# Earlier second-slice units and lifts, late gates in other memory, and residual additions moved from VectorE to accumulating transfers

## What was changed

Five parts. (1) In the first two slices of a batch the units of the second slice begin at a step of `BEGIN` and take up to three matmuls a step until they have caught up, in place of running a fixed lag behind; all end at step 16. (2) Lifts of the next batch begin in the first unit after that, more evictions of the batch before are set between the evictions of lifts, and the row statistics are taken sooner. (3) The gates of slices 13 to 15 lie in the memory of sqt, ffst2 and aT, no longer in that of ffst and w_t; the wait for 12 finished ternary halves goes, and the ternary stream runs with two buffers in place of four, one `tern` a v eviction and four after the last of slice 12. (4) The additions of the last four cv slices (12) and of the f8 units (45 of 48) to x4 are done by POOL's accumulating transfers of 128x342 floats out of tmp and dif. (5) The statistics and z3 of normalisations 7 to 10 come later and one piece at a time.

```diff
-LAG = ((0, 0, 1, 7, 9, 11), (0, 0, 0, 0, 1, 3), (0, 0, 0, 0, 1, 3))
+BEGIN = ((0, 0, 1, 7, 8, 10), (0, 0, 0, 0, 1, 3), (0, 0, 0, 0, 1, 3))
...
-    gates = at("gates", [128, 18, XP], F32, RS)
+    gates = [s_t[:, i, :] for i in range(3)] + [r_t[:, i, :] for i in range(3)]
+    gate4 = at("gate4", [128, 4, XP], F32, o_)
+    gate12 = at("gate12", [128, 12, XP], F32, o_)
+    late = [gate12[:, i, :] for i in range(12)] + [gate4[:, i, :] for i in range(4)] + gates[:2]
...
+    def f8_tile(i):
+        return (dif if i % 4 < 2 else tmp)[:, i % 2, :]
+    DIRECT = [16 * 2 + s for s in range(SL - 3, SL)]
+    MATH_AT = {(2, 0): 7, (12, 0): 8, (6, 1): 9, (5, 2): 10}
+    Z3_AT = {(4, 0): (7, 0), (6, 0): (7, 1), (8, 0): (7, 2), (10, 0): (7, 3),
+             (13, 0): (8, 0), (15, 0): (8, 1), (1, 1): (8, 2), (3, 1): (8, 3),
+             (9, 1): (9, 0), (11, 1): (9, 1), (13, 1): (9, 2), (15, 1): (9, 3),
+             (7, 2): (10, 0), (9, 2): (10, 1), (11, 2): (10, 2), (13, 2): (10, 3)}
...
+            e.dma_start(out=x4c(b, s)[:, 1 + lo:343], in_=tmp[:, CVS.index(("cv", s, b)) % 2, lo:W],
+                        accum_op=ALU.add).then_inc(s_ca[n % 2], 16)
...
+            if n not in DIRECT:
+                e.wait_ge(s_ea, EV[("f8", s, b)])
+                e.dma_start(out=x4c(b, s)[:, 1 + lo:343], in_=f8_tile(n)[:, lo:W],
+                            accum_op=ALU.add).then_inc(s_fa[n % 4], 16)
...
-            for step in range(CH + max(LAG[b])):
-                c = step + (8 if b else 6)
+            for step in range(CH):
+                c = step + (11 if b else 6)
...
+                    if step >= begin:
+                        unit_part(w, s, b, range(min(3 * (step - begin), step),
+                                                 min(3 * (step - begin) + 3, step + 1)))
...
-                    if b < 2 and j >= 2:
-                        lift(b + 1, 2 * j + h - 4)
+                    if b < 2 and 2 * j + h:
+                        lift(b + 1, 2 * j + h - 1)
...
-            if key == ("cr", SL - TAIL + 1, 2):
+            if key == ("f8", 1, 0):
                 ln_stats(7)
-            if key == ("f8", 3, 0):
+            if key == ("f8", 11, 0):
                 ln_stats(8)
-            if key == ("f8", 3, 1):
+            if key == ("f8", 4, 1):
                 ln_stats(9)
...
-                    e.wait_ge(s_tern, FF1)
-                    for i in range(2):
-                        e.wait_ge(s_wts[i], 16 * FF1 // 2)
...
-                if b and c == 3:
-                    evict("r", 3, b - 1)
-                if b and c == 5:
-                    evict("k", 3, b - 1)
+                if b and c in (2, 4, 6, 8):
+                    evict("rk"[c // 2 % 2 - 1], 2 + c // 6, b - 1)
```

More of the change, by code:

```diff
@@ L23 @@
 FIRST = 3
-LAG = ((0, 0, 1, 7, 9, 11), (0, 0, 0, 0, 1, 3), (0, 0, 0, 0, 1, 3))
 ABS = 5
+BEGIN = ((0, 0, 1, 7, 8, 10), (0, 0, 0, 0, 1, 3), (0, 0, 0, 0, 1, 3))
 TAIL = 4
-FF1 = 12
 LAST = 13
@@ L216, in build_program @@
     rstd = at("rstd", [128, 3, 3], F32, o_); o_ += 64
+    warm = at("warm", [128, 1], F32, o_); o_ += 32
     gm = at("gm", [128, CH], F32, o_); o_ += 64
@@ L258, in build_program @@
     s_ar = sem("s_ar")
+    s_fa = [sem(f"s_fa{i}") for i in range(4)]
+    s_ca = [sem(f"s_ca{i}") for i in range(2)]
     s_rl = sem("s_rl")
@@ L273, in tern_buffer @@
     def tern_buffer(t):
-        return t % 4 if t < FF1 else t % 2
+        return t % 2
     def tern_landed(t):
-        if t < FF1:
-            return 16 * (8 + t // 4 + 1)
-        return 16 * (8 + FF1 // 4 + (t - FF1) // 2 + 1)
+        return 16 * (8 + t // 2 + 1)
     def row(b, t):
@@ L288, in r_gate @@
         if s < LAST:
-            return gates[:, 3 + TRIPLES.index((s, b)) % 3, :]
-        return gates[:, 6 + 3 * (s - LAST) + b, :]
+            return gates[3 + TRIPLES.index((s, b)) % 3]
+        return late[3 * (s - LAST) + b]
     def k_gate(s, b):
         if s < LAST:
-            return gates[:, TRIPLES.index((s, b)) % 3, :]
-        return gates[:, (15 + 3 * (s - LAST) + b) % 18, :]
+            return gates[TRIPLES.index((s, b)) % 3]
+        return late[9 + 3 * (s - LAST) + b]
     def bank(key):
@@ L320, in ln_cols, with wait_f8, wait_cv @@
         return 1 + lo_of("o" if n < 6 else "f8", b), 343
+    def f8_tile(i):
[3 more added lines that the diff above has]
+    Z3_AT = {(4, 0): (7, 0), (6, 0): (7, 1), (8, 0): (7, 2), (10, 0): (7, 3),
[3 rows of a table added]
+    def wait_f8(e, s, b):
+        i = 16 * b + s
+        if i in DIRECT:
+            e.wait_ge(s_x5, DIRECT.index(i) + 1)
+        else:
+            e.wait_ge(s_fa[i % 4], 16 * (i // 4 + 1))
+    def wait_cv(e, s, b):
+        if s < SL - TAIL:
+            e.wait_ge(s_ed, EV[("cv", s, b)])
+        else:
+            i = TAIL * b + s - SL + TAIL
+            e.wait_ge(s_ca[i % 2], 16 * (i // 2 + 1))
     CVS = [key for key in ORDER if key[0] == "cv"]
@@ L354, in tern_load @@
         def tern_load(t):
[L355 to L360, removed]
+            if t >= 2:
+                e.wait_ge(s_tern, t - 1)
             j = tern_buffer(t)
@@ L368, in tern_store @@
                         ).then_inc(s_wts[t % 2], 16)
-        for t in range(4):
+        for t in range(2):
             tern_load(t)
[L372 to L378, removed]
+        for t in range(32):
             tern_store(t)
@@ L501, in pool_prog @@
                     i += 1
-        while i < len(LOADS):
+        while LOADS[i] != ("f8", 1):
             if i in ADD_AT:
@@ L507, in pool_prog @@
             i += 1
+        for n, (s, b) in enumerate((s, b) for b in range(3) for s in range(SL - TAIL, SL)):
+            lo = lo_of("cv", b)
+            while i < len(LOADS) and FREE_AT[i] <= U[("cr", s, b)]:
+                load(i)
+                i += 1
+            e.wait_ge(s_ed, EV[("cv", s, b)])
+            e.dma_start(out=x4c(b, s)[:, 1 + lo:343], in_=tmp[:, CVS.index(("cv", s, b)) % 2, lo:W],
+                        accum_op=ALU.add).then_inc(s_ca[n % 2], 16)
+        while i < len(LOADS):
+            load(i)
+            i += 1
+        for n in range(48):
+            b, s = n // 16, n % 16
+            lo = lo_of("f8", b)
+            if n not in DIRECT:
+                e.wait_ge(s_ea, EV[("f8", s, b)])
+                e.dma_start(out=x4c(b, s)[:, 1 + lo:343], in_=f8_tile(n)[:, lo:W],
+                            accum_op=ALU.add).then_inc(s_fa[n % 4], 16)
     def tensor_prog(e):
@@ L595, in tensor_prog @@
         for b in range(3):
-            for step in range(CH + max(LAG[b])):
-                c = step + (8 if b else 6)
+            for step in range(CH):
+                c = step + (11 if b else 6)
                 if c < CH:
                     lift(b, c)
-                for (w, s), lag in zip([(w, s) for s in range(2) for w in "rkv"], LAG[b]):
-                    k = step - lag
-                    if k == 0:
+                for (w, s), begin in zip([(w, s) for s in range(2) for w in "rkv"], BEGIN[b]):
+                    if step == begin:
                         unit_begin(w, s, b)
-                    if 0 <= k < CH:
-                        unit_part(w, s, b, [k])
+                    if step >= begin:
+                        unit_part(w, s, b, range(min(3 * (step - begin), step),
+                                                 min(3 * (step - begin) + 3, step + 1)))
             for j, (w, s) in enumerate((w, s) for s in range(2, HEAD) for w in "rkv"):
@@ L705, in evict @@
                     e.wait_ge(s_abs, 32)
-                    e.wait_ge(s_tern, FF1)
-                    for i in range(2):
-                        e.wait_ge(s_wts[i], 16 * FF1 // 2)
                     e.wait_ge(s_mixv, 48)
-                elif w == "k" and (s, b) == (LAST + 1, 0):
+                elif w == "k" and (s, b) == (LAST + 2, 1):
                     e.wait_ge(s_ed, EV[("v", LAST - 1, 2)])
@@ L719, in evict @@
                 if i >= 4:
-                    e.wait_ge(s_x5, i - 3)
-                e.activation(aT[:, i % 4, lo:W], bank(key)[:, lo:W], AF.Identity,
+                    wait_f8(e, (i - 4) % 16, (i - 4) // 16)
+                elif i >= 2:
+                    for j in range(2):
+                        e.wait_ge(s_ca[j], 16 * 3 * TAIL // 2)
+                e.activation(f8_tile(i)[:, lo:W], bank(key)[:, lo:W], AF.Identity,
                              bias=vec[:, V_FB, s:s + 1], scale=scale_t[:, 0:1]).then_inc(s_ea, 1)
@@ L753, in square @@
             if last[0] == "f8":
-                e.wait_ge(s_x5, 16 * last[2] + last[1] + 1)
+                wait_f8(e, last[1] - 1, last[2])
+                wait_f8(e, last[1], last[2])
+            elif last[0] == "cv":
+                wait_cv(e, last[1] - 1, last[2])
+                wait_cv(e, last[1], last[2])
             else:
@@ L781, in x3 @@
             e.activation(Xh[:, b, k, lo:W], x4c(b, k)[:, 1 + lo:343], AF.Copy).then_inc(s_x3b, 1)
+        e.wait_ge(s_ones, 1)
```

(80 more changed lines are left out.)

## The program it belongs to

```python
h = _layernorm(x, ln1_g, ln1_b); hp = _shift(h)
xr = tm_mu_r * h + (1.0 - tm_mu_r) * hp          # xk, xv alike
r = jax.nn.sigmoid(jnp.einsum('btc,dc->btd', xr, tm_Wr))
...
ek = jnp.exp(tm_u + k); wkv = ek * v / (ek + 1e-08)
x = x + jnp.einsum('btc,dc->btd', r * wkv, tm_Wout)
h2 = _layernorm(x, ln2_g, ln2_b)                 # xr2, xk2 mixed alike
...
k2 = jnp.square(jax.nn.relu(jnp.einsum('btc,dc->btd', xk2, cm_Wk)))
x = x + r2 * jnp.einsum('btc,dc->btd', k2, cm_Wv)
...
x = _layernorm(x0 + x)
scale = jnp.mean(jnp.abs(weight))
w_t = jnp.clip(jnp.round(weight / (scale + EPS)), -1.0, 1.0)
x = _layernorm(x + jnp.einsum('bsi,oi->bso', x, w_t * scale) + bias)
```

## Baseline

| what | before |
|---|---|
| median of 3 runs (lowest, highest) | 1067.19 us (1066.63, 1070.8) |
| the profiled execution: time, span of its slowest core | 1068.82 us, 1067.3 us |
| PE busy | 947.5 us, 89% |
| DVE busy, ACT busy, POOL busy | 590.6, 362.5, 177.1 us |
| accumulating transfers x4b<-x1s (POOL's queue) | 6 of 688.0 KB, median 13.8 us to landing |
| PE busy, tenths, 40 slices of 26.7 us | 1696889999999879989998899999999997799980 |
| granted PE clock, tenths | 9899889999999989999999999999999998899995 |

### Its profile

One profiled execution on the slowest core, in us unless ns is written; L12 is line 12 of the kernel. 1 busy time (PEld: TensorE's weight loads), 2 busy tenths in 40 slices (PEclk: granted clock), 3 DMA queues, 4 the chain that ended last, 5 costly groups with the idle time before them and its releaser, 6 DMA issues.

```text
span 1067.3 us, 18584 instructions; the slowest of 8 cores (1059.6 to 1067.3 us)
## 1 busy us (share of the span) xinstructions
PE 947.5 (89%) x6326; PEld 630.9 (59%) x6326; DVE 590.6 (55%) x862; ACT 362.5 (34%) x660; POOL 177.1 (17%) x253
## 2 busy tenths in 40 slices
PE   1696889999999879989998899999999997799980
PEld 1464666666666546656665566666666664566650
DVE  4978761111113612356898866143544647787896
ACT  3857321344420011112425564211111123565431
POOL 2623330000000002000135534301101100000000
PEclk9899889999999989999999999999999998899995
DMA  8980137999966849993797028999998902100122
GB/s 184 215 196 1 21 42 118 210 243 220 257 157 145 200 90 175 194 244 151 144 208 134 2 75 188 196 223 223 222 215 197 188 19 79 60 1 28 81 102 110
DMA packets 41708, 153.68 MB, mean 144 GB/s; under 512 B 4624, under 2 KB 8848, under 8 KB 40848
## 3 DMA queue, kind: packets, MB, share of 16 engines
q0 software_dynamic: 19008, 71.38, 39.0%
q1 hardware_dynamic: 17424, 55.75, 17.5%
q10 hardware_dynamic: 5184, 25.36, 7.1%
HBM read 190.09 MB, written 21.10 MB: 198 GB/s over the span
## 4 chain that ended last, share of the span: by engine, by line
PE 60%; DVE 15%; DMA 11%; issue 8%; ACT 3%; DVEq 1%; POOL 1%; SPq 0%; ACTq 0%; POOLq 0%
PE ps L582 58%; DVE M L964 5%; DMA ffst<-wt_ffn 4%; DMA wsl<-wt_o 3%; DMA wts<-w_t 2%; DVE X L915 1%; DVE x4b L915 1%; DMA rows<-xr 1%; DVE S L1006 1%; DVE S L1003 1%; DVE x4a L915 1%; ACT aT L774 1%; DVE w_t L989 1%; PE ps L529 1%; PE ps L532 1%
## 5 line engine op out<-in xcount | busy, mean ns | idle before, releaser
L582 PE MATMUL ps<-M,wsl 128*128 128x342 bf16 (+1 forms) x2304 | 354.2, 313 | 29.1 <-DVE mb L976 14.4
L582 PEld LDWEIGHTS ps<-M,wsl 128*128 128x128 bf16 x2304 | 228.3, 99 | 143.2 <-issue 34.7
L582 PE MATMUL ps<-mb,wsl 128*128 128x342 bf16 (+2 forms) x1536 | 226.8, 310 | 9.3 <-DVE mb L1059 5.1
L582 PE MATMUL ps<-Xh,wsl 128*128 128x342 bf16 (+1 forms) x1536 | 223.4, 308 | 0.0
L582 PEld LDWEIGHTS ps<-mb,wsl 128*128 128x128 bf16 x1536 | 149.6, 98 | 86.8 <-issue 11.8
L582 PEld LDWEIGHTS ps<-Xh,wsl 128*128 128x128 bf16 x1536 | 149.6, 97 | 74.1 <-issue 0.8
L974 DVE TENSOR_TENSOR tmp<-ps,gates 128x342 f32<-128x342 f32 (+1 forms) x48 | 24.6, 513 | 202.4 <-PE ps L582 166.7
L582 PE MATMUL ps<-Xh,w 128*128 128x342 bf16 (+1 forms) x768 | 112.8, 310 | 0.0
L964 DVE SCALAR_TENSOR_TENSOR M<-dif,vec,aT 128x342 bf16<-128x342 f32 (+1 forms) x144 | 90.1, 697 | 18.1 <-POOL dif L444 18.1
L582 PEld LDWEIGHTS ps<-Xh,w 128*128 128x128 fp8e4 x768 | 75.6, 98 | 37.5 <-issue 1.0
L1069 DVE TENSOR_TENSOR tmp<-ps,r_t 128x342 f32<-128x342 f32 (+1 forms) x48 | 24.5, 511 | 100.6 <-PE ps L582 100.6
(11 more groups left out here) (101 smaller groups left out, 771.3 us busy)
## 6 DMA issues: line engine op xcount, KB each, us to landing
ffst<-wt_ffn SPq DMA_DIRECT2D x64, 512.0 KB, 11.5
X<-xB ACTq DMA_DIRECT2D x12, 688.0 KB, 13.5
x1s<-X ACTq DMA_DIRECT2D x12, 688.0 KB, 10.3
wsl<-wt_r POOLq DMA_DIRECT2D x16, 512.0 KB, 9.5
wsl<-wt_k POOLq DMA_DIRECT2D x16, 512.0 KB, 12.2
wsl<-wt_v POOLq DMA_DIRECT2D x16, 512.0 KB, 10.7
wsl<-wt_o POOLq DMA_DIRECT2D x16, 512.0 KB, 19.9
wsl<-wt_ck POOLq DMA_DIRECT2D x16, 512.0 KB, 17.8
```

The lines of the kernel that those rows point to most:

```text
L582: mm = e.matmul(bank(key)[:, lo:W], lhs[:, k, :], rhs, start=(k == 0), stop=(k == CH - 1))
```

## On the chip

Run time went up by 0.96%.

The kernel after took 1078.19 us (median of 4 runs, 1077.92 to 1079.47), the kernel before 1068.99 us beside it (median of 4 runs); the ratio is 1.0096 with a 95% interval of 1.0067 to 1.0124. The change made the kernel slower by 0.96%. One of the four runs of before, at 1193 us, was in the chip's slower state; such runs, here and in the experiments, count in the medians but not in the ratios.

A forecast was written before the change was run, and what follows sets the result against it. PE was taken to bound the kernel, busy for 947.5 of 1067.3 us, so only its waits could be won. The terms 10 + 11 + 12 - 3 = 30 us gave 1037 us, with a range of 1023 to 1054 us.

The forecast's parts named there:

- Start: At the kernel's start, units that catch up and earlier lifts would cut PE's waits and let DVE mix sooner: 10 us gained.
- The wait for lifts: At the start, PE's 11.4 us of waiting for lifts to be evicted, named among the waits to be won.
- Ternary halves: In the r and k units, w_t stores and slice 13's gate wait leave the chain, banks come free sooner: 11 us gained.
- End, additions off VectorE: At the end, PE's 15.6 us wait for late folded sums shrinks as 57 additions leave VectorE and normalisations spread: 12 us gained.
- 3 us for statistics and tiles that come late: Set against the gains: normalisation 6's statistics hang on a transfer, and a few tiles may come free late: 3 us lost.
- the tail behind it: After PE's last unit, 25 us with VectorE's final normalisation and the store, claimed to stay as it was.
- The rival that I named: In f8 units, slow accumulating transfers hold tiles: 4.5 us per four units, 54 us, ending near 1090 us; unlikely (slower: 0.06).
- The two parts that I priced for the first half: Start and Ternary halves, priced at 10 us and 11 us gained.

## Looking back

### Why the prediction was wrong

The prediction was 1037 us, range 1023 to 1054; measured were 1078.19 us.

**Start: right in size, the source in part.** I expected 10 us from second-slice units that catch up and from earlier lifts. The last lift began at 129.4 us in place of 141.9, and by 150 us PE had done 680 matmuls in place of 621, at 0.145 us each 8.5 us of work more. The wait for lifts that I named as a source stayed (11.4 to 13.1 us); the gain came through the waits for v evictions and gates, 12.2 us before 150 us in the kernel before and 3.7 us after.

**Ternary halves: right in kind, too small.** I expected 11 us from gates that lie in other memory and no longer wait for stored ternary weights. The r, k, v units ended 25.9 us sooner, 8.5 of it from the start, so 17.4 us came here. PE ran 704 matmuls without a break where it had waited, at a granted clock of 1.00 in place of 0.95 between 300 and 400 us, and two buffers were enough.

**The units between (o and ck): not foreseen.** They took 4.1 us longer. 3.2 us of it are PE being busy longer, at a granted clock of 0.97 in place of 0.99; why is open.

**End, additions off VectorE: the step that failed.** I counted 12 us gained, because PE waits for sums that VectorE folds late and 57 additions would leave VectorE for transfers that add into their destination; against that I set 3 us for statistics and tiles that come late. The cr and cv units did become 10.6 us shorter (234.2 to 223.6 us from first to last matmul), 7.7 us of it a wait for sums that is gone. But the f8 stage (the units of the ternary layer) became 32.9 us longer, and the tail behind it, which I said would stay, 8.6 us (its wait for the last sums was 17.7 us in place of 8.2): together 41.5 us against the 3 that I had set. (The tail was also misread: before the change it was 30.3 us, not 25.) I followed the transfer from VectorE's side and from the tile's side, and not from that of its next reader: ScalarE's square for the variance. ScalarE took its instructions in order, and the square of a pair of units stands right behind the pair's evictions. Before, it waited there for VectorE's additions, 2.5 us at a time, 58.4 of 125.0 us, and PE hardly waited; now for an issue by POOL and a landing, 4.2 us at a time, 97.2 of 157.9 us, and no later bank was evicted meanwhile. ScalarE turned out a pair of units in 6.6 us (5.2 before) where PE needs 4.64 us. This is the main cause of the outcome, and it is shown: with nothing changed but the squares moved one pair (two units) later, the kernel took 1026.7 us, 51.5 us less; with the f8 additions put back on VectorE alone it took 1048.6 us; the f8 transfers alone, put into the kernel before, made it about 36 us slower. The Trainium skill's "Perfetto Trace Analysis", section "Tensor Engine Instruction (MATMUL, LD_WEIGHTS)", states the rule: "ACT/DVE/GPSIMD are strict FIFO". The trace agrees: no eviction passed a waiting square.

**The rival that I named: wrong.** I feared tiles that stay taken for more than four units (9.3 us), if a transfer of 175 KB took the 13.8 us of one of 688 KB, and priced it at 1090 us. The transfers took about 3 us from issue to landing, and with the squares moved the stage took 119.2 us on the same four tiles, PE waiting for 1.6 us of them. The Trainium skill's "DMA: Bandwidth & Descriptors", section "Anatomy of one DMA — SWDGE (gpsimd) path", gives 2.0 us plus the bytes over 436 GB/s, an estimate of 2.4 us for 175,104 bytes. The medians here, 2.9 to 3.9 us for accumulating transfers of 170 to 171 KB, lie somewhat above it, and the measurement decides.

**The sum.** The two parts that I priced for the first half were worth 25.9 us against 21. With the squares two units later the kernel was 10 us below my forecast, so moving the additions was sound (12 to 14 us gained in that order), and the place of the squares in one engine's order undid it. My expectation that the f8 additions put back on VectorE would give 1028 to 1038 us was 10 us short too. Moving the squares in that kernel as well gained 7.7 us, so their place costs something even with VectorE's additions; but its f8 stage was then still 129.3 us, longer than the 125.0 of the kernel before with its squares unmoved. The rest comes from something else in the change, the later statistics, pieces of the normalisations or casts of the next batch's input, or the other tiles (PE waited 5.3 us for casts with the additions back, none before); how it divides was not tried.

### What to carry to other kernels

When work is moved from an engine to a transfer, look for every instruction that reads its result and at where that instruction stands in its own engine's order: here a wait of 4.2 us before each square made the stage 157.9 us long right behind the producer, and 119.2 us with one more pair of independent work between. Judge such a change together with that placement: here the same transfers were worth +29.6 us in one order and -14.2 us in the other. And an engine that is busy a third of the time (ScalarE, 33%) can be the limit of a stage; what it waits for tells so, not its share. Its idle time before the change was no reserve either: 58.4 of 125.0 us were waits inside its order, and 38.8 us more of them lengthened the stage by 32.9 us.

### What the runs showed of the hardware

An accumulating transfer of 170 to 171 KB from SBUF to SBUF on POOL's queue landed 2.9 to 3.9 us after its issue (medians), and POOL spent 0.9 to 1.0 us on issuing one. With the squares moved, 45 of them ran beside PE at a granted clock of 1.00, and PE waited for none directly: its 1.6 us of waits were for casts and a sum. The granted clock of PE was 0.79 and 0.91 in two stretches in which it was busy for only 11.7 and 14.8 of 20 us, and 1.00 in the same stretches when it did not wait; but it was 1.00 also in a stretch (980 to 1000 us, kernel after) in which it was busy for 14.4 of 20 us.
